# A fused four-block transformer kernel: set-up merged into the tile loop, an expert sum moved to VectorE, the last tile's grids moved to VectorE, another order

**Trace summary.** How to read it: one execution, slowest core, us unless ns; L and a number is a source line. 1 busy time by engine, 2 the same in 40 slices (tenths; PEclk the granted TensorE clock), 3 DMA queues, 4 the chain that set the end, 5 groups by cost and what they waited for, 6 DMA issues and landing times.

```text
span 920.2 us, 15190 instructions
## 1 busy us (share of the span) xinstructions
PE 722.2 (78%) x4406; PEld 566.0 (62%) x4406; DVE 642.0 (70%) x2713; ACT 532.3 (58%) x1340; POOL 530.2 (58%) x298
## 2 busy tenths in 40 slices
PE   7664787887888798888898788888878887876737
PEld 5642465666666576667676576666666666664626
DVE  2314256468786979778767887787879787978375
ACT  1023434576757585757567684857585758564533
POOL 0014321666858494849385867758494949483335
PEclk9757757599989999988889999998999899987868
DMA  8000000000000000000000000000000000000000
GB/s 225 8 0 0 1 1 1 1 8 1 4 1 4 1 2 1 5 10 4 1 4 1 4 1 1 4 2 4 1 4 2 3 1 4 2 3 1 4 1 6
DMA packets 5395, 7.67 MB, mean 8 GB/s; under 512 B 929, under 2 KB 4258, under 8 KB 5122
## 3 DMA queue, kind: packets, MB, share of 16 engines
q10 hardware_dynamic: 1472, 3.64, 1.4%
q1 hardware_dynamic: 3842, 3.07, 1.3%
HBM read 5.66 MB, written 1.05 MB: 7 GB/s over the span
## 4 chain that ended last, share of the span: by engine, by line
POOL 48%; issue 31%; PE 8%; DVE 6%; ACT 2%; POOLq 0%; DVEq 0%; ACTq 0%
POOL sums L656 22%; POOL prod L627 9%; POOL prod L640 8%; POOL prob_even L614 3%; POOL rs_d L590 2%; DVE wexp L1577 1%; PE ps L1016 1%; PE ps L1001 1%; POOL rs_b L590 1%; POOL b_sc L590 1%; PE ps L1032 1%; POOL rs_a L590 1%; ACT prob_even L737 1%; PE ps L1188 1%; PE ps L1141 1%
## 5 line engine op out<-in xcount | busy, mean ns | idle before, releaser
L656 POOL TENSOR_TENSOR sums<-sim 128x1024 f32<-128x1024 f32 x128 | 254.3, 2004 | 26.0 <-DVE floor L1553 14.6
L1141 PE MATMUL ps<-ident,wexp 128*128 128x128 f32 x1024 | 152.3, 300 | 10.1 <-DVE wexp L1577 10.1
L1141 PEld LDWEIGHTS ps<-ident,wexp 128*128 128x128 f32 x1024 | 134.1, 157 | 22.8 <-issue 11.7
L1577 DVE SCALAR_TENSOR_TENSOR wexp<-sums,floor 128x1024 f32<-128x1024 f32 x80 | 132.9, 1665 | 1.7 <-POOL sums L656 1.7
L754 ACT ACTIVATE prob_t<-ps 128x512 f32<-128x512 f32 x144 | 76.5, 531 | 63.1 <-PE ps L1016 62.5
L640 POOL TENSOR_TENSOR prod<-att,qkv 128x1024 f32<-128x1024 f32 x32 | 92.7, 2917 | 25.7 <-ACT att L781 25.7
L627 POOL TENSOR_TENSOR prod<-qkv 128x1024 f32<-128x1024 f32 x32 | 88.1, 2771 | 16.4 <-DVE qkv L1347 16.4
L590 POOL TENSOR_TENSOR rs_c<-var_c,half 128x1 f32<-128x1 f32 x16 | 8.8, 549 | 148.3 <-DVE var_c L1292 148.3
L1035 PE MATMUL ps<-VC,prob_t 128*128 128x72 f32 (+1 forms) x640 | 81.8, 286 | 10.6 <-ACT prob_t L754 10.3
L1301 DVE TENSOR_REDUCE nmax<-ps 128x6 f32<-128x924 f32 x48 | 53.5, 1116 | 52.4 <-PE ps L999 32.9
L1016 PE MATMUL ps<-ident,prob_even 128*128 128x128 f32 x320 | 57.3, 297 | 39.3 <-POOL prob_even L614 12.6
(11 more groups left out here) (224 smaller groups left out, 1637.0 us busy)
## 6 DMA issues: line engine op xcount, KB each, us to landing
xs<-in_x ACTq DMA_DIRECT2D x1, 1024.0 KB, 10.8
out_x<-xs SPq DMA_DIRECT2D x16, 64.0 KB, 1.5
cbuf<-in_ctx_t SPq DMA_DIRECT2D x4, 153.8 KB, 2.2
we<-in_f_we ACTq DMA_DIRECT2D x1, 512.0 KB, 14.2
pk_wq<-in_pk_wq SPq DMA_DIRECT2D x1, 512.0 KB, 12.2
down<-in_pk_down ACTq DMA_DIRECT2D x1, 512.0 KB, 14.8
up<-in_pk_up ACTq DMA_DIRECT2D x1, 512.0 KB, 15.5
row_sb<-in_rows SPq DMA_DIRECT2D x1, 326.0 KB
```

The lines of the kernel that those rows point to most:

```text
L656: pool.tensor_tensor(sums[:, h % NSUM, :, :], sim[:, h, :].unsqueeze(2).to_broadcast([P, KEYS, KEYS]), sim[:, PH + h, :].unsqueeze(1).to_b ...
L1141: mm = pe.matmul(ps[:, WBANK + c // 4, (c % 4) * P:(c % 4 + 1) * P], wexp[:, h % NEXP, c * P:(c + 1) * P], ident[:, :], is_transpose=True, ...
L1577: dve.scalar_tensor_tensor(out=wexp[:, h % NEXP, :], in0=e, scalar=floor[:, h:h + 1], in1=e, op0=ALU.is_ge, op1=ALU.mult).then_inc(done(f" ...
```

**Old kernel.**

| | before |
|---|---|
| median of 3 runs | 924.19 us |
| profiled execution, its own time | 921.91 us |
| span of the profile | 920.2 us |
| TensorE matmul busy | 722.2 us (78%) |
| TensorE weight load busy | 566.0 us (62%) |
| VectorE busy | 642.0 us (70%) |
| ScalarE busy | 532.3 us (58%) |
| GpSimd busy | 530.2 us (58%) |
| mean granted TensorE clock | 0.883 of full speed |
| grid products on GpSimd, 128 of them | 254.3 us, 2.004 us each |
| masks on VectorE, 80 of them | 132.9 us, 1.665 us each |

**Computes.**

```python
x = x + tanh(g_xattn[0]) * cross_attention_0(layernorm(x), ctx)          # "a": 8 heads, 154 context rows
x = x + tanh(g_ffn[0])   * ffn_0(layernorm(x))                           # "b": below
x = x + tanh(g_xattn[1]) * cross_attention_1(layernorm(x), ctx, mask)    # "c": 16 heads, as units 1 and 2
x = x + tanh(g_ffn[1])   * product_key_ffn(layernorm(x))                 # "d": below

def ffn_0(x):                      # attention between the 16 heads of one token, then 8 small dense experts
    q, k, v = projections(rmsnorm(x))
    x  = x + (softmax(q @ k.T) @ v) @ Wo + bo
    h2 = rmsnorm(x)
    gate = softmax(h2 @ Wg + bg)
    return x + einsum('btd,edf,bte->btf', h2, We, gate)

def product_key_ffn(x):            # 8 heads, 32 + 32 keys, top 16 of each half, top 16 of their sums
    sx, sy = top_k(sim[0], 16), top_k(sim[1], 16)
    scores, indices = top_k(sx[..., :, None] + sy[..., None, :], 16)
    h = gelu(x . table_down[indices]) * softmax(scores)
    return h . table_up[indices]
```

**Modification.** There is one block instead of two. The set-up's instructions stand ahead of each engine's loop with no barrier between, the temporary buffers of the set-up lie in `wexp`, and a first user waits for the folded operand that it needs (`folded`). Tile 0 of x is loaded by itself, and tile 0's way through unit 0 up to the normalised probabilities (`first=True`) stands among the folds; two folds (`vc`, `wc`) moved behind the first tile's values and projection. `b_tsum` is gone: x2 is the ninth row of `y_g`, and VectorE adds all nine by one reduction (`b_mix`). For the last tile VectorE forms all eight grids (`last_grid`) and GpSimd none. The lists of the four engines have another order and the loop is cut at another place; `SHARED` follows.

```diff
-        with ExitStack() as tmp:
...
-            block = tmp.enter_context(nc.Block())
...
+        def folded(eng, steps, name, t):
+            if t == 0:
+                eng.wait_ge(steps.sem, steps.after(name, 0))
...
-        x2 = sb("x2", [P, D])
-        y_g = sb("y_g", [P, EXPERTS, D])
+        y_g = sb("y_g", [P, EXPERTS + 1, D])
+        x2 = y_g[:, EXPERTS, :]
+        mixed = sb("mixed", [P, D])
...
-            def b_tsum(t):
-                if not there(t):
-                    return
-                vacated(pe, "b_tsum", t)
-                pe.matmul(ps[:, BANK3, 0:D], ident[:, :], x2[:, :], start=True, stop=False)
-                wait(pe, "b_y0", t)
-                wait(pe, "b_y1", t)
-                for e in range(EXPERTS):
-                    mm = pe.matmul(ps[:, BANK3, 0:D], ident[:, :], y_g[:, e, :], start=False, stop=(e == EXPERTS - 1))
-                mm.then_inc(done("b_tsum"), 1)
...
+            def b_mix(t):
+                if not there(t):
+                    return
+                wait(dve, "b_y0", t)
+                wait(dve, "b_y1", t)
+                wait(dve, "b_res", t - 1)
+                dve.tensor_reduce(mixed[:, :], y_g[:, :, :].rearrange("p e n -> p n e"), X_AXIS, ALU.add)\
+                    .then_inc(done("b_mix"), 1)
+
             def b_res(t):
-                wait(dve, "b_tsum", t)
-                dve.scalar_tensor_tensor(out=x_of(t), in0=ps[:, BANK3, 0:D], scalar=tg[:, 2:3], in1=x_of(t),
+                wait(dve, "b_mix", t)
+                dve.scalar_tensor_tensor(out=x_of(t), in0=mixed[:, :], scalar=tg[:, 2:3], in1=x_of(t),
                                          op0=ALU.mult, op1=ALU.add).then_inc(done("b_res"), 1)
...
             def d_sums(h, t):
-                if not there(t):
+                if not there(t) or t == TILES - 1:
                     return
...
+            def last_grid(h, t):
...
+                dve.tensor_tensor(sums[:, h % NSUM, :, :],
+                                  sim[:, h, :].unsqueeze(2).to_broadcast([P, KEYS, KEYS]),
+                                  sim[:, PH + h, :].unsqueeze(1).to_broadcast([P, KEYS, KEYS]), ALU.mult)\
+                    .then_inc(LAST(f"l{h}"), 1)
+
             def d_mask(h, t):
                 if not there(t):
                     return
-                wait(dve, f"d_s{h}", t)
+                if t == TILES - 1:
+                    last_grid(h, t)
+                    dve.wait_ge(LAST.sem, LAST.after(f"l{h}", 0))
+                else:
+                    wait(dve, f"d_s{h}", t)
...
+                while t == TILES - 1 and h + 1 in ON_ACT:
+                    h += 1
+                    last_grid(h, t)
```

GpSimd's list, before and after (the other three are changed in the same manner):

```diff
             def body(i):
-                d_sums(7, i - 5)
-                norm(0, i - 2)
-                rsqrt_var("c", i - 3)
-                rsqrt_var("a", i)
-                rsqrt_var("b", i - 2)
-                d_sums(0, i - 4)
-                d_sums(1, i - 4)
-                b_qk(0, i - 2)
-                b_qk(1, i - 2)
-                d_sums(2, i - 4)
-                d_sums(3, i - 4)
-                d_sums(4, i - 4)
-                b_av(0, i - 2)
-                b_av(1, i - 2)
-                d_sums(5, i - 4)
-                rsqrt_var("d", i - 3)
-                d_sums(6, i - 4)
-                b_pow3(i - 2)
+                rsqrt_var("c", i - 4)
+                rsqrt_var("b", i - 3)
+                b_qk(0, i - 3)
+                b_qk(1, i - 3)
+                d_sums(0, i - 5)
+                d_sums(1, i - 5)
+                d_sums(2, i - 5)
+                d_sums(3, i - 5)
+                b_av(0, i - 3)
+                b_av(1, i - 3)
+                d_sums(4, i - 5)
+                d_sums(5, i - 5)
+                norm(0, i - 2)
+                b_pow3(i - 3)
+                rsqrt_var("d", i - 4)
+                d_sums(6, i - 5)
+                d_sums(7, i - 5)
+                rsqrt_var("a", i - 1)
```

More of the change, by code:

```diff
@@ L485, in flamingo_kernel, with scratch @@
         stored = sem("stored")
+        LAST = Steps(sem("last_sums"), "l0 l1 l2 l3 l4 l5 l6 l7")
         half_set = sem("half_set")
+        scratch_at = [0]
+        def scratch(parts, *shape):
+            n = 1
+            for q in shape:
+                n *= q
+            a = scratch_at[0]
+            scratch_at[0] = a + n
+            v = wexp[0:parts, :, :].rearrange("p n g -> p (n g)")[:, a:a + n]
+            names = "abc"[:len(shape)]
+            return v.rearrange(f"p ({' '.join(names)}) -> p {' '.join(names)}", **dict(zip(names, shape))) if len(shape) > 1 else v
@@ new lines, in flamingo_kernel, with row @@
+        row_sb = scratch(P, ROW_TOTAL)
+        def row(name):
+            a, b = ROWS[name]
+            return row_sb[:, a:b]
+        wvt0 = scratch(HD0, UNIT, CD)
+        wout0 = scratch(HD0, UNIT, D)
+        wk1 = scratch(CD, D)
+        wqt1 = scratch(P, D)
+        f_wdt = scratch(64, D)
+        f_wup = scratch(64, 2 * D)
+        f_bd = scratch(64, P)
+        pk_wq = scratch(PK, 2 * PH, D)
+        pk_keys = scratch(PK, 2 * PH, KEYS)
+        own4 = scratch(P, 4, 4)
+        heads_of = scratch(P, CHUNKS, UNIT)
@@ L590, in power, with rsqrt_var @@
                 pool.tensor_tensor(out_[:, 0:n], in_[:, 0:n], half[:, 0:n], ALU.pow).then_inc(done(name), 1)
-            def rsqrt_var(s, t):
-                if not there(t):
+            def rsqrt_var(s, t, first=False):
+                if not there(t) or (s == "a" and t == 0 and not first):
                     return
@@ L606, in b_pow3, with norm @@
                 power("b_pow3", b_sc[:, 4:5], b_sc[:, 3:4])
-            def norm(u, t):
-                if not there(t):
+            def norm(u, t, first=False):
+                if not there(t) or (u == 0 and t == 0 and not first):
                     return
@@ L683, in _ @@
+            pool.wait_ge(half_set, 1)
+            rsqrt_var("a", 0, first=True)
+            norm(0, 0, first=True)
             bodies(pool, body)
@@ L686, in _, with normed @@
         def _(act):
-            def normed(s, t):
-                if not there(t):
+            def normed(s, t, first=False):
+                if not there(t) or (s == "a" and t == 0 and not first):
                     return
@@ L704, in b_resid, with turned @@
                     .then_inc(done("b_xr"), 1)
-            def turned(s, t):
-                if not there(t):
+            def turned(s, t, first=False):
+                if not there(t) or (s == "a" and t == 0 and not first):
                     return
@@ L724, in q_out, with exps @@
                                bias=mark[0:ROWS_C, 0:1]).then_inc(done("c_aq"), 1)
-            def exps(u, t):
-                if not there(t):
+            def exps(u, t, first=False):
+                if not there(t) or (u == 0 and t == 0 and not first):
                     return
@@ L830, in b_scaled @@
                 if r == 0:
-                    wait(act, "b_tsum", t - 1)
+                    wait(act, "b_mix", t - 1)
                 for e in range(4 * r, 4 * r + 4):
@@ L962, in body @@
                 ctx_ak(i - 1)
+                normed("a", i)
                 prob_out(1, 1, i - 2)
+                ctx_e(1, i - 3)
+                turned("a", i)
+                prob_out(1, 2, i - 2)
+                d_mask_act(1, i - 3)
+                exps(2, i - 2)
+                b_aexp(i - 1)
+                prob_out(2, 0, i - 2)
+                d_gelu(i - 3)
+                prob_out(2, 1, i - 2)
+                prob_out(2, 2, i - 2)
+                exps(0, i)
+                oc_out(i - 2)
@@ new lines, in body @@
+                b_aavt(i - 1)
+                ctx_e(2, i - 3)
+                b_resid(i - 1)
+                b_sq(i - 1)
+                ctx_f(1, i - 3)
+                b_ax2t(i - 1)
+                ctx_f(0, i - 2)
+                ctx_av(i)
+                ctx_f(2, i - 3)
+                normed("d", i - 2)
+            act.dma_start(wk1[:, :], d_wk1).then_inc(wt1, 16)
+            act.dma_start(wqt1[:, :], d_wqt1).then_inc(wt1, 16)
+            act.dma_start(wv1[:, :], d_wv1).then_inc(wt1, 16)
@@ L964, in _ @@
+            act.activation(G[:, 0, 6 * CTX:FLAT], ps[:, 2, 0:2 * CTX], ACT.Copy).then_inc(A("g0"), 1)
+            act.wait_ge(T.sem, T.after("cw", 0))
+            act.activation(cw[:, :], ps[0:CD, 5:7, :].rearrange("p k n -> p (k n)"), ACT.Copy,
+                           scale=tg[0:CD, 0:1]).then_inc(A("cw"), 1)
+            exps(0, 0, first=True)
             bodies(act, body)
@@ L967, in _, with turn @@
         def _(pe):
-            def turn(s, t):
-                if not there(t):
+            def turn(s, t, first=False):
+                if not there(t) or (s == "a" and t == 0 and not first):
                     return
+                if s == "b":
+                    folded(pe, V, "kb", t)
+                    folded(pe, A, "vt1", t)
+                if s == "d":
+                    folded(pe, V, "vc", t)
```

(123 more changed lines are left out.)

581 lines of the change are left out of this document (242 added, 339 removed), and 28 rows, old and new, of tables (LINES, SHARED).

**Outcome.** Run time went up by 5.2%.

The changed kernel takes 970.42 us (median of 4 runs, 968.93 to 974.77), the kernel before 923.42 us in the same comparison: a ratio of 1.0519, 95% interval 1.0454 to 1.0584. It is 47 us slower.

A forecast was written before the change was run, and what follows sets the result against it. The prediction took TensorE to set the pace mid-run. From 924.2 us it took off 20 (set-up), 15 (sums of experts, fifteen steps) and 4 (last tile), giving 885 us, between 862 and 907.

The forecast's parts named there:

- That TensorE sets the pace, and that products taken from it shorten a step: Mid-run step: identity products leave TensorE, at least 1.79 us per tile; counted 1.0 us a step, 15 us over fifteen.
- That the reduction fits into VectorE's gaps: Sum of experts: VectorE takes one reduction, about 1.4 us, in a 49 us step only about 80% filled.
- The reduction's size: VectorE's sum of experts over 1152 elements: about 1.4 us, scaled from 1.21 us for 1024.
- The 20 us of the set-up: Start: tile 0's scores to normalisation run among the folds; about half of 42.5 us won, 20 us, all on the path.
- The 4 us of the last tile's grids: Last tile: eight products and five masks on VectorE, 1.2 us each, take 15.6 us; 4 us won.
- The other order: Repeated step: the unseen new order must pay for VectorE's extra work, so 1.0 us a step counted instead of 1.8.
- The way to a slower end that was named: New order makes VectorE and GpSimd wait for each other: step grows 2.5 us, about 937 us; chance of slower 0.07.

The follow-up runs named there:

- three edits: Changed kernel, all work kept: lists reordered around the attention, 1000.81 us; TensorE's order changed between attention output and gate, 977.64 us; both together, 1026.23 us.

**Why the prediction was wrong.**

The forecast was 885 us, between 862 and 907; the kernel takes 970.42 us against 923.42 before. The main cause is the sum of the experts on VectorE. Moved by itself, with the old order, the old set-up and the old last tile, it makes the kernel 974.98 us: the whole loss. Cut to two of nine rows (0.42 instead of 2.1 to 2.2 us; seven experts left out) it gives 939.07 us with the old order and 942.99 us with the new one. It is not the only cause in the changed kernel: with the nine products put back on TensorE and the new order kept, it took 974.79 us, and VectorE waited 4.2 us for them in every tile.

- **That TensorE sets the pace, and that products taken from it shorten a step.** This is the step that failed. It was read from busy shares (44.25 of 50 us on TensorE against 37.64 on VectorE). But in the kernel before, VectorE waited for the nine products in 2 of 16 tiles only: they ran beside a mask of VectorE's that ended in the same moment (650.23 and 650.20 us in one step). They were free where it counts. Taking them away won nothing: even with a sum of 0.42 us in their place the old kernel took 939.07 us, 1.0194 of its time (1.0137 to 1.0252). TensorE then only waited longer for the second attention's input, 3.2 instead of 1.6 us a step.

- **That the reduction fits into VectorE's gaps.** VectorE is idle for a fifth of a step, but not there. The reduction stands behind the gated outputs and ahead of the residual, from which the next attention's norm, ScalarE's input and TensorE's turn follow, so most of it counts. In the new order, 1.79 us less of it gave 27.4 us; in the trace each of 15 steps became 1.47 us shorter. Idle time of an engine is room only where the work is not waited for. A counter-test fits in part: with 1.5 us of VectorE's work a tile left out just ahead of the reduction, some 18 us of the 21.0 us won came back as a wait for ScalarE (26.1 instead of 8.2 us), but that execution's step was still 0.78 us shorter.

- **The reduction's size.** It was put at 1.4 us, by elements, from a reduction over 1024 elements of 1.21 us. It measured 2.21 us. That reference reads neighbouring elements; this one reads with a step of 128. From 256 to 1152 elements it grows by 1.79 us, 1.99 ns for each element more, while sums over neighbours grow from 0.41 us (256) to 1.21 us (1024), 1.04 ns for each. But the step alone does not make the price: the two rows have the same step and took 0.42 us. Why nine rows cost more for each element stays open. The Trainium skill's page "SBUF — State Buffer", section "Door 1: The DMA port swizzle", says that each access that goes to a new line of 16 bytes costs extra; the nine rows agree with it, the two rows do not show it.

- **Old order: more than the reduction's own length.** There, 1.68 us more of reduction (nine rows against two) made 35.9 us in 15 steps, 2.4 us each. In the traces a step grew from 49.05 us to 50.32 with two rows and 53.26 with nine. TensorE waits for the second attention's input, which hangs on the residual: 1.6 us in the kernel before, 3.2 and 4.9 us with the reductions. In the 7 us behind this wait its granted clock was 0.86, then 0.72 and 0.56, in most steps with nine rows 0.50, the lower level, where the same score products took 1.91 instead of 1.04 us. The Trainium skill's page "TensorE: Matmul & The Clock Gate", section "Part 1: The HAM clock gate", says that a TensorE that is idle falls back to the lower clock; these traces agree. So the way from that input to the sum of the next query, key and value, on the same chain, grew from 7.6 us to 8.3 and 9.6. With the reduction's own 0.42 and 2.10 us that makes 1.1 of the 1.27 us and 4.1 of the 4.21 us by which a step grew. This is added up from one trace each, and the one with nine rows is the longest of its runs (982.35 us); no run held the clock still.

- **The 20 us of the set-up.** The first unit's result did come 14.7 us earlier (52.9 against 67.6 us), but the first residual of the block only 3.4 us (97.4 against 100.8). The fold of the search keys, which had been part of the set-up, now stands on TensorE behind the first tile's projection, ahead of the next batch's context keys. TensorE's and then ScalarE's timeline of the changed kernel:

```profile
58.95 7.04 PE L975 MATMUL ps<-wexp 64*128 64x32 f32 x32 [0.65 <-DVE qkv L1289]
65.91 4.37 PE L142 MATMUL ps<-cbuf,wk 96*64 96x154 f32 x16
```

```profile
70.38 0.93 ACT L719 ACTIVATE kt<-ps 64x924 f32<-64x924 f32 x1 [13.84 <-PE ps L142]
...
72.74 0.41 ACT L632 ACTIVATE att<-att 128x256 f32<-128x256 f32 x1
```

  ScalarE, in order, waited 13.84 us for the keys of the next batch before it took the first tile's exponential, whose input VectorE had ready at 65.8 us. From the projection's sum to that exponential it took 13.8 us (58.9 to 72.7); in the kernel before it took 7.0 us (73.3 to 80.3). So 6.8 of the 14.7 us were lost there, and 4.2 more between the exponential and the residual (24.7 against 20.5 us), where the reduction of 2.2 us stands.

- **The 4 us of the last tile's grids.** They were 1.9 us: 18.1 instead of 20.0 us. VectorE's eight grids and five masks took 15.8 us (942.73 to 958.50), against 15.6 forecast; what the sum left out is ScalarE's last mask of 2.3 us, which follows them. Nothing of it shows at the end: from the last residual of the second attention to the end it takes as long as before (50.4 us before, 51.0 after).

- **The other order.** It was left as an unknown that "must pay for VectorE's extra work". With the sum cut on both sides, new and old order with all that belongs to them take 942.99 and 939.07 us, so it paid for nothing: a step is 50.66 us in the new order and 50.32 in the old, against 49.05 before. What lengthens the new one was not separated. It did bring collisions of its own: the attention's subtraction takes 2.14 us beside GpSimd's grids and 0.43 us with three of the grids cut to a quarter. That run was some 28 us faster than the change, but GpSimd had less work in it too, so the collisions' own price is not shown. The Trainium skill's page "SBUF — State Buffer", section "Who interferes with whom", says that a VectorE instruction with two inputs in SBUF contends with a GpSimd instruction that reads SBUF, and that the pair of ports they share is an exclusive lock; the trace agrees: the subtraction began at 692.82 us, GpSimd's grid ended at 694.67 us, the subtraction at 694.96 us.

- **The way to a slower end that was named**, VectorE and GpSimd waiting for each other so that a step grows by 2.5 us, came near in size (3.1 us a step) and in part in kind, but it was laid to the order and not to the sum, and taken for unlikely.

**What to carry to other kernels.**

Before moving work off the engine with the highest busy share, look up who waits for that work and how often; work that is waited for in 2 of 16 cases is already nearly free, and in its new place it may not be. Look, too, at what the relieved engine does with the time: here TensorE only waited longer, and its granted clock fell behind the wait. Price a reduction from one with the same access pattern and the same number of elements in each sum, and judge a move by the engine's list at that very point, not by its mean idle time. In lists that are strictly in order, a call moved ahead of a wait moves the wait: three edits that shortened a piece of the chain made the kernel slower or left it as it was.

**What was not expected of the hardware.**

A VectorE subtraction of 256 elements took 0.42 us alone and 2.14 us beside GpSimd's grids, in 13 of 16 tiles. And fewer matmuls did not make TensorE less busy in proportion: 13% fewer in 500 us took 4.5% less time, at a granted clock of 0.89 instead of 0.95. A VectorE reduction that adds up two elements, 128 apart, for each of 128 sums took about as long as one over 256 neighbouring elements (0.42 and 0.41 us); with nine elements for each sum, 1152 in all, it took 2.21 us, against 1.21 us for 1024 neighbours.
